# A graph-attention layer on one core: tile 2's mask moved from the tensor engine to POOL, the pair's DMA transposes issued earlier, masks made one step further ahead

## The chip, the cores and the metric

The kernel runs on 1 core of one Trainium2 chip. The metric is the device time in microseconds (us), the median of 3 runs.

## The reference

The inputs are x (8 batches, 1024 rows, 128 features, float32), adj (8, 1024, 1024, int32, with values 0 and 1 only) and four vectors a of 128 numbers. One layer is computed, followed by a residual and a layer norm:

```python
def _edge_scores(h, a_k):
    e = jnp.einsum('bid,bjd->bij', h * a_k[:, 0], h)
    return jax.nn.leaky_relu(e, negative_slope=LEAKY_SLOPE)
e_0 = _edge_scores(h, a_0)
...
scores = jnp.where(adj == 1, e_0, NEG_INF)
...
alpha = jax.nn.softmax(scores, axis=-1)
return jnp.einsum('bij,bjd->bid', alpha, h)
...
x = _layernorm(x + _L0_gnn_ref(x, adj, ...), axis=-1)
```

As adj holds only 0 and 1, the fast path of the kernel computes e_0 alone; a fault flag, looked at once at the end, would start a general path.

## The kernel before

The 8 batches times 1024 rows are 64 tiles of 128 rows, numbered g = 0 to 63; tile g belongs to batch b = g // 8. The program of each engine is written out by hand as one loop over steps g = 0 to 63 in which the stages of several tiles are interleaved, and semaphores tie the engines together. In step g:

- TensorE: `edges(g + 3)` (six matmuls of 512 columns at L525: the scaled rows of x against the rows of x, in pairs of float16 parts, into PSUM), `transposes(g + 1)` (eight float32 transposes of the probabilities, L594), `gather(g)` (24 matmuls, L669 to L672: transposed probabilities times `x_pair`).
- ScalarE: `slope(g + 3)` (L559, the leaky part into `sloped`), `split_high(g + 1)` (L603, high float16 part of the transposed probabilities), `exponentials(g + 2)` (L581), and one `normalise` (L745). In some steps `prepare_high` (L411) or `prepare_scaled` (L424) for the next batch.
- VectorE: `split_rest(g)` (L611, the low part, in two halves), `residual(g - 1)` (L685, writes y), moments and statistics, `merge(g + 2)` (L571: edges plus `sloped`, and the row's minimum). In some steps `prepare_rest` (L417), `prepare_scaled_rest` (L430) or `turn_squares` (L396).
- POOL: `add_mask(g + 3)` (L504: adds the tile's mask to `sloped`, both in SBUF), `make_mask(g + 5)` (L492: turns an adj tile into 0 or minus a huge number), and, twice in four steps, small operations for the layer norm (L718, L727, L732, L735).
- SP: the DMA queue. Its list is a loop over g = 6 to 63: `load_adj(g)` (L333), which waits until the mask of tile g - 6 is made, and after certain loads `turn_x` (L474, two DMA transposes that fill the slot of `x_pair` for a batch), `load_squares` (L359), `load_x` (L350) and `store_out` (L364). A wait in this list holds all that stands behind it.

Tiles for which the mask is added by TensorE instead (`masked_on_pe`, L495) are tiles 0 to `PLAIN - 1` and tile 63: two more matmuls, identity times mask, close the accumulation of `edges` (L533), and `merge` waits for `slope` alone. For all others `merge(g)` waits for `add_mask(g)` through the semaphore `masked_ready`.

x is needed in two layouts. `hT` (features on partitions) is prepared for batch b in the middle of batch b - 1 in halves of 512 columns (h = 2b and 2b + 1): `prepare_high`, `prepare_rest`, `prepare_scaled`, `prepare_scaled_rest`; the last of these raises `hT_ready`. For batch 1 the halves come from `prepare_transposes` on TensorE (L388), which for the second half waits until the first half is through. `x_pair` (rows on partitions) is then made from the first two parts of `hT` by the two DMA transposes of `turn_x(b)`; `gather` of a batch's first tile waits for them (`pair_landed`).

Ahead of its loop POOL makes the masks of tiles 0 to 4, with the split of the first x (L464) between those of tiles 2 and 3. Ahead of its loop TensorE runs edges of tiles 0, 1 and 2 and the transposes of tile 0, with some filler matmuls (L842).

Of the kernel before, what the change touches and what calls it, by code (L numbers as in the profile page):

```python
# [28 lines left out]
WARM_UP = 7  # L29
WARM_GAP = 6  # L30
ADJ_SLOTS = 6
MASK_SLOTS = 6
X_SLOTS = 3
ROW_SLOTS = 3
Q = 4
# [3 lines left out]
PREP = {"turn": (-3, 2), "high": (-2, 2), "rest": (-1, 3), "scaled": (0, 3), "scaled_rest": (1, 4)}  # L39
PE_MASKED = 0  # L40
PLACE = 256
PLAIN = 3


def gnn_layer(nc, x, adj, a_all, out):
    B, N, D = x.shape
    T = N // P
# [4 lines left out]
    with ctx:  # L52
        def sb(name, shape, dt=F32):
            return ctx.enter_context(nc.sbuf_tensor(name, shape, dt))
# [4 lines left out]
        def sem(name):  # L59
            return ctx.enter_context(nc.semaphore(name))  # L60
# [50 lines left out]
        G = B * T  # L111
# [10 lines left out]
        adj_in = sb("adj_in", [P, ADJ_SLOTS, N], I32)  # L122
        mask = sb("mask", [P, MASK_SLOTS, N], BF16)
        ident_bf = sb("ident_bf", [P, P], BF16)
# [43 lines left out]
        prep_rest_ready = sem("prep_rest_ready")  # L168
        prep_scaled_ready = sem("prep_scaled_ready")
        hT_ready = sem("hT_ready")  # L170
# [157 lines left out]
        def load_adj(sp, g):  # L328
            if g >= ADJ_SLOTS:

                sp.wait_ge(mask_ready, g - ADJ_SLOTS + 1)
            s = g % ADJ_SLOTS
            sp.dma_start(adj_in[:, s, :], adjg[g]).then_inc(adj_loaded[s], 16)  # L333

        def load_first_half(eng, k):

            h = slice(k * Q, (k + 1) * Q)
            eng.dma_start(x_raw[:, 0, h, 0:D], xd[0, :, h, :]).then_inc(first_loaded[k], 16)

        def load_first_adj(eng, k):  # L340

            c = slice(k * BANK, (k + 1) * BANK)
            eng.dma_start(adj_in[:, 0, c], adjg[0][:, c]).then_inc(first_adj_loaded[k], 16)

        def load_x(sp, b):
            if b >= X_SLOTS:

                sp.wait_ge(y_ready, (b - X_SLOTS + 1) * T)
            s = b % X_SLOTS
            sp.dma_start(x_raw[:, s, :, 0:D], xd[b]).then_inc(x_loaded[s], 16)  # L350

        def load_squares(sp, b):

            if b >= 4:

                sp.wait_ge(turned_ready, 2 * (b - 3))
            for a in range(D // SQUARE):
                rows = slice(a * SQUARE, (a + 1) * SQUARE)
                sp.dma_start(x_squares[rows, b % 2, :].rearrange("r (m c) -> r m c", c=SQUARE),  # L359
                             x[b, :, rows].rearrange("(m r) c -> r m c", r=SQUARE)).then_inc(squares_loaded[b % 2], 16)  # L360

        def store_out(sp, i):
            sp.wait_ge(out_ready, i + 1)
            sp.dma_start(outq[i], y_out[:, i % 2, :, :]).then_inc(out_stored[i % 2], 16)  # L364
# [101 lines left out]

        def turn_x(sp, b):

            sp.wait_ge(hT_ready, 2 * b + 2)
            if b >= 2:  # L470

                sp.wait_ge(pv_ready, (b - 1) * T)
            for part in range(2):
                sp.dma_start_transpose(x_pair[:, b % 2, :, (1 - part) * D:(2 - part) * D],  # L474
                                       hT[:, b % 2, part, :]).then_inc(pair_landed[b % 2], 16)
# [7 lines left out]
        def make_mask(pool, g):  # L483

            pool.wait_ge(adj_loaded[g % ADJ_SLOTS], 16 * (g // ADJ_SLOTS + (1 if g % ADJ_SLOTS else 0)))
            if g in range(MASK_SLOTS, MASK_SLOTS + PLAIN):

                pool.wait_ge(edges_ready, g - MASK_SLOTS + 1)
            if g >= MASK_SLOTS + PLAIN:

                pool.wait_ge(masked_ready, g - MASK_SLOTS - PLAIN + 1)
            pool.tensor_scalar(mask[:, g % MASK_SLOTS, :], adj_in[:, g % ADJ_SLOTS, :], -1.0, NO_EDGE,  # L492
                               ALU.add, ALU.mult).then_inc(mask_ready, 1)

        def masked_on_pe(g):  # L495

            return N if g < PLAIN or g == G - 1 else PE_MASKED

        def add_mask(pool, g):

            c = masked_on_pe(g)
            pool.wait_ge(sloped_ready, g + 1)
            pool.wait_ge(mask_ready, g + 1)  # L503
            pool.tensor_tensor(sloped[:, g % 2, c:N], sloped[:, g % 2, c:N], mask[:, g % MASK_SLOTS, c:N],  # L504
                               ALU.add).then_inc(masked_ready, 1)
# [56 lines left out]
        def merge(dve, g):  # L562
# [3 lines left out]
            else:  # L566
                dve.wait_ge(masked_ready, g - PLAIN + 1)
            if g >= ROW_SLOTS:
# [188 lines left out]
        def needs_general(eng):  # L757

            eng.wait_ge(flag_ready, 1)
            return eng.value_load(fault_flag[0:1, 0:1]) != 0  # L760

        @block.sync
        def _(sp):
            sp.dma_start(a_0[:, :], a_all[0]).then_inc(a_0_loaded, 16)
            load_first_half(sp, 1)
            load_first_adj(sp, 1)
            for g in range(1, 4):
                load_adj(sp, g)
            load_x(sp, 1)
            for g in range(4, ADJ_SLOTS):  # L770
                load_adj(sp, g)
            load_x(sp, 2)
            for k in range(KINDS):
                sp.dma_start(a_cols[:, k:k + 1], a_all[k]).then_inc(a_loaded, 16)
            for g in range(ADJ_SLOTS, G):
                load_adj(sp, g)
                if g % T == 0 and g // T - 1 in range(1, B - 1):
                    turn_x(sp, g // T - 1)
                if g % T == 1 and g // T + 1 in range(2, B):
                    load_squares(sp, g // T + 1)  # L780
                if g % T == 4 and g // T + 1 in range(X_SLOTS, B):
                    load_x(sp, g // T + 1)
                if g % Q == 3 and g >= 5 * Q:
                    store_out(sp, g // Q - 5)
            turn_x(sp, B - 1)
            for i in range(QUADS - 5, QUADS - 1):
                store_out(sp, i)
            sp.wait_ge(out_ready, QUADS)
            sp.dma_start(outq[QUADS - 1][:, 0:2, :], y_out[:, 1, 0:2, :]).then_inc(last_stored[0], 16)
            sp.wait_ge(last_out_ready, 2)  # L790
            sp.dma_start(outq[QUADS - 1][:, 3, :], y_out[:, 1, 3, :]).then_inc(last_stored[2], 16)
            sp.wait_ge(out_stored[0], 16 * QUADS // 2)
            sp.wait_ge(out_stored[1], 16 * (QUADS // 2 - 1))
            general_needed = needs_general(sp)
            for k in range(3):
                sp.wait_ge(last_stored[k], 16)
            with sp.If(general_needed):
                general_sync(sp)

        @block.gpsimd  # L800
        def _(pool):
            pool.memset(ident[:, :], 0.0).then_inc(ident_zeroed, 1)
            pool.memset(power[:, :], -0.5)
            pool.memset(ones[:, :], 1.0)
            pool.wait_ge(ident_zeroed, 1)
            pool.affine_select(out=ident[:, :], in_=ident[:, :], compare_op=ALU.not_equal, fill=1.0, base=0,
                               pattern=[[-1, P]], channel_multiplier=1).then_inc(ident_ready, 1)
            pool.wait_ge(ident_ready, 1)
            pool.tensor_copy(ident_bf[:, :], ident[:, :]).then_inc(consts_ready, 1)
            pool.memset(x_pair[:, :, :, 2 * D:2 * D + 2], X_SCALE)  # L810
            pool.memset(x_raw[:, :, :, D:D + 1], 0.0)
            pool.memset(faults[:, 3 * G + 1:3 * G + 2], float(G)).then_inc(ones_ready, 1)
            scale_first_x(pool)
            make_first_mask(pool, 0)
            make_first_mask(pool, 1).then_inc(mask_ready, 1)
            make_mask(pool, 1)
            make_mask(pool, 2)
            for k in range(2):
                rest_first_x(pool, k)
            make_mask(pool, 3)  # L820
            make_mask(pool, 4)
            for g in range(G):
                if g % Q == 2 and g >= Q:
                    variances(pool, g - Q - 2, Q, variance_ready)
                    inverse_std(pool, g // Q - 1, g - Q - 2, Q)
                if g % Q == 3 and g >= Q:
                    shifts(pool, g // Q - 1, g - Q - 3, Q)
                if g + 3 < G - 1:
                    add_mask(pool, g + 3)
                if g + 5 < G:  # L830
                    make_mask(pool, g + 5)
            inverse_std(pool, QUADS - 1, G - Q, 2)
            shifts(pool, QUADS - 1, G - Q, 2)
            inverse_std(pool, QUADS, G - 2, 1)
            inverse_std(pool, QUADS + 1, G - 1, 1)
# [179 lines left out]
```

## Time and profile before

| | |
|---|---|
| median of 3 runs | 249.43 us (249.34 to 249.51) |
| the profiled execution's own time | 249.2 us |
| its span, first to last instruction | 247.4 us |
| busy share of the span: TensorE matmul, weight load | 97%, 75% |
| VectorE, ScalarE, POOL | 91%, 94%, 90% |
| mean granted TensorE clock | 0.995 of full speed |

The profiled execution is one run; 1.8 us of its time lie outside the span. In the profile PE is the matmul side of TensorE, PEld its weight load, DVE is VectorE, ACT is ScalarE, SP issues the DMAs. Instructions are grouped by their line of the kernel (L504 is line 504). Times within the run count from the start of the span. Ends of matmuls are modelled, so that consecutive ones overlap; a new start right after the last issue is the surer mark. In a timeline a row's start plus its length is its end; in brackets stands the time that the engine idled before it and what ended the wait.

### The profile page before, as it was taken

Reading aid. Unit: us, or ns where it says so; the run is one execution under the profiler, and the core shown is the slowest. Engines: PE = TensorE matmul, PEld = TensorE weight load, DVE = VectorE, ACT = ScalarE, POOL = GpSimd, SP = SyncE. Lnnn points to the kernel's source line nnn. Section 1 sums busy time; section 2 is a strip of 40 time slices with the busy share of each in tenths; the row PEclk is TensorE's granted clock in tenths of the full one; section 3 lists DMA queues with packets and bytes.
Section 4 is the critical chain, followed back from the end, with each engine's and each line's share of the span. In section 5 each row is a group of like instructions: output and inputs, shape, how many; then the busy total and the mean of one; then the engine's idle time right before and its main releaser. Section 6 shows DMA issues by size and latency. Waiting matters only on the chain.

```text
span 247.4 us, 6843 instructions
## 1 busy us (share of the span) xinstructions
PE 239.8 (97%) x2478; PEld 185.4 (75%) x2478; DVE 224.9 (91%) x540; ACT 231.6 (94%) x291; POOL 221.5 (90%) x205
## 2 busy tenths in 40 slices
PE   8999999999999999999999999999999999999982
PEld 3467877787788778778877877887788778778872
DVE  0669999999999999999998999999999998898896
ACT  2899989999999999999999999999999999999893
POOL 2949789999999999999999999999999999999723
PEclk9999999999999999999999999999999999999997
DMA  6999945997498956998499975899669554920104
GB/s 183 367 355 267 289 159 181 206 222 247 126 258 172 331 170 197 253 182 279 168 231 226 238 244 188 203 180 317 196 165 249 157 172 152 185 66 4 42 3 127
DMA packets 66673, 49.21 MB, mean 199 GB/s; under 512 B 41936, under 2 KB 58320, under 8 KB 66640
## 3 DMA queue, kind: packets, MB, share of 16 engines
q1 hardware_dynamic: 65824, 48.18, 72.8%
q10 hardware_dynamic: 816, 0.59, 0.8%
q8 instruction: 20, 0.33, 0.5%
q14 instruction: 13, 0.11, 0.1%
HBM read 40.90 MB, written 4.19 MB: 182 GB/s over the span
## 4 chain that ended last, share of the span: by engine, by line
issue 46%; POOL 46%; DMA 3%; DVE 2%; PE 1%; POOLq 1%; SPq 1%; ACT 0%
POOL mask L492 24%; POOL sloped L504 16%; DMA adj_in<-in_adj 3%; POOL std_inv L727 2%; POOL neg_mean L732 1%; POOL variance L718 1%; POOL x_pair L464 1%; POOL shift L735 1%; DVE pT_lo L636 0%; DVE pT_lo L611 0%; DVE neg_scores L571 0%; POOLq L52 0%; PE ps_out L669 0%; ACT pT_hi L630 0%; POOLq L503 0%
## 5 line engine op out<-in xcount | busy, mean ns | idle before, releaser
L504 POOL TENSOR_TENSOR sloped<-sloped,mask 128x1024 f32<-128x1024 f32 x60 | 128.2, 2137 | 7.3 <-ACT sloped L559 6.5
L525 PE MATMUL ps_edge<-hT 128*128 128x512 f16 x378 | 91.8, 379 | 0.2
L669 PE MATMUL ps_out<-x_pair,pT_hi 128*128 128x129 f16 x504 | 88.5, 220 | 0.5 <-DVE y L685 0.2
L672 PE MATMUL ps_out<-x_pair,pT_lo 128*128 128x129 f16 x504 | 88.5, 220 | 0.0
L671 PE MATMUL ps_out<-x_pair,pT_hi 128*128 128x128 f16 x504 | 88.4, 219 | 0.0
L611 DVE SCALAR_TENSOR_TENSOR pT_lo<-ps_trans,pT_hi 128x512 f16<-128x512 f32 x124 | 79.4, 681 | 7.7 <-ACT pT_hi L603 6.4
L571 DVE CUSTOM_DVE_ANT_0 neg_scores<-ps_edge,sloped 128x1024 f32<-128x1024 f32 x64 | 77.6, 1213 | 5.7 <-POOL sloped L504 3.6
L581 ACT ACTIVATE probs<-neg_scores,row_min 128x1024 f32<-128x1024 f32 x64 | 73.8, 1154 | 0.1
L559 ACT ACTIVATE sloped<-ps_edge 128x1024 f32<-128x1024 f32 x64 | 65.7, 1026 | 6.4 <-PE ps_edge L525 4.0
L594 PEld LDWEIGHTS ps_trans<-ident,probs 128*128 128x128 f32 x496 | 56.6, 141 | 15.6 <-ACT probs L581 8.1
L492 POOL TENSOR_SCALAR mask<-adj_in 128x1024 bf16<-128x1024 int32 x63 | 65.8, 1044 | 0.6 <-DMA adj_in<-in_adj 0.5
L594 PE MATMUL ps_trans<-ident,probs 128*128 128x128 f32 x496 | 65.1, 274 | 0.2
L603 ACT ACTIVATE pT_hi<-ps_trans 128x1024 f16<-128x1024 f32 x62 | 63.5, 1023 | 0.0
L525 PEld LDWEIGHTS ps_edge<-hT 128*128 128x128 f16 x378 | 34.3, 98 | 31.1 <-issue 1.0
L669 PEld LDWEIGHTS ps_out<-x_pair,pT_hi 128*128 128x128 f16 x504 | 49.3, 98 | 1.8 <-DMA x_pair<-hT 1.0
L671 PEld LDWEIGHTS ps_out<-x_pair,pT_hi 128*128 128x128 f16 x504 | 49.3, 98 | 0.6
L672 PEld LDWEIGHTS ps_out<-x_pair,pT_lo 128*128 128x128 f16 x504 | 49.3, 98 | 0.0
L745 ACT ACTIVATE y_out<-y,shift,std_inv 128x128 f32<-128x128 f32 x62 | 29.9, 491 | 0.8 <-DMA out<-y_out 0.8
L685 DVE SCALAR_TENSOR_TENSOR y<-x_raw,ps_out 128x129 f32<-128x129 f32 x63 | 21.7, 345 | 0.0
L727 POOL TENSOR_TENSOR std_inv<-variance,power 128x4 f32<-128x4 f32 (+2 forms) x18 | 17.2, 953 | 4.2 <-DVE variance L718 3.0
L691 DVE BATCH_NORM_STATS2 stats<-y 128x6 f32<-128x128 f32 x64 | 18.6, 290 | 0.1
L696 DVE BATCH_NORM_AGGREGATE mean_var<-stats 128x2 f32<-128x6 f32 x64 | 11.0, 172 | 0.0
(75 smaller groups left out, 119.0 us busy)
## 6 DMA issues: line engine op xcount, KB each, us to landing
adj_in<-in_adj SPq DMA_DIRECT2D x63, 512.0 KB, 4.3
out<-y_out SPq DMA_DIRECT2D x15, 256.0 KB, 4.4
x_raw<-in_x SPq DMA_DIRECT2D x7, 512.0 KB, 7.2
x_squares<-in_x SPq DMA_DIRECT2D x24, 128.0 KB, 5.0
x_raw<-in_x ACTq DMA_DIRECT2D x1, 256.0 KB, 3.7
x_raw<-in_x SPq DMA_DIRECT2D x1, 256.0 KB, 4.8
adj_in<-in_adj ACTq DMA_DIRECT2D x1, 256.0 KB, 4.6
adj_in<-in_adj SPq DMA_DIRECT2D x1, 256.0 KB, 5.6
```

The costliest lines, as they stand in the source:

```text
L492: pool.tensor_scalar(mask[:, g % MASK_SLOTS, :], adj_in[:, g % ADJ_SLOTS, :], -1.0, NO_EDGE, ALU.add, ALU.mult).then_inc(mask_ready, 1)
L504: pool.tensor_tensor(sloped[:, g % 2, c:N], sloped[:, g % 2, c:N], mask[:, g % MASK_SLOTS, c:N], ALU.add).then_inc(masked_ready, 1)
L525: last = pe.matmul(z[:, c:c + BANK], hT[:, b % 2, kind, rows], hT[:, b % 2, m, c:c + BANK], start=start, stop=stop)
L559: act.activation(sloped[:, g % 2, :], ps_edge[:, g % 2, :], ACT.Relu, scale=(1.0 - SLOPE) / SLOPE).then_inc(sloped_ready, 1)
L571: dve.tensor_tensor_reduce(out=neg_scores[:, g % ROW_SLOTS, :], in0=ps_edge[:, g % 2, :], in1=sloped[:, g % 2, :], scale=-1.0 / E_SCALE, s ...
L581: act.activation(probs[:, g % ROW_SLOTS, :], neg_scores[:, g % ROW_SLOTS, :], ACT.Exp, bias=row_min[:, g:g + 1], scale=-1.0).then_inc(prob ...
L594: last = pe.transpose(ps_trans[:, j, :], probs[:, g % ROW_SLOTS, j * P:(j + 1) * P], ident[:, :])
L603: act.activation(pT_hi[:, g % 2, :], ps_trans[:, :, :].rearrange("p t d -> p (t d)"), ACT.Copy, scale=P_SCALE).then_inc(hi_ready, 1)
L611: dve.scalar_tensor_tensor(pT_lo[:, g % 2, half], ps_trans[:, k * Q:(k + 1) * Q, :].rearrange("p t d -> p (t d)"), P_SCALE, pT_hi[:, g % 2 ...
L669: pe.matmul(place[:, 0:D + 1], pT_hi[:, g % 2, pj], x_pair[:, b % 2, j, D:2 * D + 1], start=(j == 0), stop=False)
L671: pe.matmul(place[:, 0:D], pT_hi[:, g % 2, pj], x_pair[:, b % 2, j, 0:D], start=False, stop=False)
L672: last = pe.matmul(place[:, 0:D + 1], pT_lo[:, g % 2, pj], x_pair[:, b % 2, j, D:2 * D + 1], start=False, stop=(j == T - 1))
```

## The change

`PLAIN` goes from 3 to 2: tile 2 gets its mask from POOL like most tiles. POOL does that add ahead of its loop, behind mask 4, and then makes mask 5 there as well. In the loop it makes the mask of tile g + 6 in step g, for which `mask` has seven slots. SP issues `turn_x(b)` behind the load of adj tile 8b + 7 instead of 8b + 8, and its wait is now for `prep_rest_ready` (the two parts of `hT` that it reads) instead of `hT_ready` (all four).

```diff
-MASK_SLOTS = 6
+MASK_SLOTS = 7
...
-PLAIN = 3
+PLAIN = 2
...
         def turn_x(sp, b):
-            sp.wait_ge(hT_ready, 2 * b + 2)
+            sp.wait_ge(prep_rest_ready, 2 * b)
...
-                if g % T == 0 and g // T - 1 in range(1, B - 1):
-                    turn_x(sp, g // T - 1)
+                if g % T == T - 1 and g // T in range(1, B - 1):
+                    turn_x(sp, g // T)
...
             make_mask(pool, 4)
+            add_mask(pool, 2)
+            make_mask(pool, 5)
             for g in range(G):
...
-                if g + 5 < G:
-                    make_mask(pool, g + 5)
+                if g + 6 < G:
+                    make_mask(pool, g + 6)
```

On TensorE in the head, from the edges of tile 2 to the prepare transposes (`ps_edge` is the PSUM of the edges, `ident_bf` the identity), this stood before:

```order
L525 MATMUL ps_edge<-hT 128x512 [waits scores_ready,first_rest_ready]
L525 MATMUL ps_edge<-hT 128x512 x5
L533 MATMUL ps_edge<-mask,ident_bf 128x512 [waits mask_ready]
L533 MATMUL ps_edge<-mask,ident_bf 128x512
L594 MATMUL ps_trans<-ident,probs 128x128 [waits hT_ready,probs_ready]
L594 MATMUL ps_trans<-ident,probs 128x128 x7
L388 MATMUL ps_prep<-ident,x_raw 128x128 [waits hT_ready,x_loaded1,ones_ready]
```

and this stands now:

```order
L525 MATMUL ps_edge<-hT 128x512 [waits scores_ready,first_rest_ready]
L525 MATMUL ps_edge<-hT 128x512 x5
L594 MATMUL ps_trans<-ident,probs 128x128 [waits hT_ready,probs_ready]
L594 MATMUL ps_trans<-ident,probs 128x128 x7
L388 MATMUL ps_prep<-ident,x_raw 128x128 [waits hT_ready,x_loaded1,ones_ready]
```

The two mask matmuls are gone; the transposes follow the edges directly.

On SP around the transposes of batches 1 and 2 (`x_squares` and `x_raw` are loads of later x) this stood before:

```order
L333 DMA adj_in<-in_adj 128x1024 [waits mask_ready] x7
L474 DMA_TRANSPOSE x_pair<-hT 128x8x128 [waits hT_ready]
L474 DMA_TRANSPOSE x_pair<-hT 128x8x128
L333 DMA adj_in<-in_adj 128x1024 [waits mask_ready]
L359 DMA x_squares<-in_x 32x32x32 x4
L333 DMA adj_in<-in_adj 128x1024 [waits mask_ready] x3
L350 DMA x_raw<-in_x 128x8x128 [waits y_ready]
L333 DMA adj_in<-in_adj 128x1024 [waits mask_ready] x3
L364 DMA out<-y_out 128x4x128 [waits out_ready]
L333 DMA adj_in<-in_adj 128x1024 [waits mask_ready]
L474 DMA_TRANSPOSE x_pair<-hT 128x8x128 [waits pv_ready,hT_ready]
```

and this stands now:

```order
L333 DMA adj_in<-in_adj 128x1024 [waits mask_ready] x6
L474 DMA_TRANSPOSE x_pair<-hT 128x8x128 [waits prep_rest_ready]
L474 DMA_TRANSPOSE x_pair<-hT 128x8x128
L333 DMA adj_in<-in_adj 128x1024 [waits mask_ready] x2
L359 DMA x_squares<-in_x 32x32x32 x4
L333 DMA adj_in<-in_adj 128x1024 [waits mask_ready] x3
L350 DMA x_raw<-in_x 128x8x128 [waits y_ready]
L333 DMA adj_in<-in_adj 128x1024 [waits mask_ready] x3
L474 DMA_TRANSPOSE x_pair<-hT 128x8x128 [waits pv_ready,prep_rest_ready]
```

The transposes moved ahead of one adj load, and from batch 2 on also ahead of a store where one stands there. The pair of the last batch stays behind the loop.

On POOL at the end, the last adds and masks stood so:

```order
L504 TENSOR_TENSOR sloped<-sloped,mask 128x1024 [waits mask_ready,sloped_ready]
L492 TENSOR_SCALAR mask<-adj_in 128x1024 [waits masked_ready,adj_loaded2]
L718 TENSOR_TENSOR variance<-mean_var,eps_part 128x4 [waits eps_ready,moments_ready]
L727 TENSOR_TENSOR std_inv<-variance,power 128x4 [waits variance_ready]
L504 TENSOR_TENSOR sloped<-sloped,mask 128x1024 [waits mask_ready,sloped_ready]
L492 TENSOR_SCALAR mask<-adj_in 128x1024 [waits masked_ready,adj_loaded3]
L732 TENSOR_SCALAR neg_mean<-mean_var 128x4
```

and stand now so:

```order
L504 TENSOR_TENSOR sloped<-sloped,mask 128x1024 [waits mask_ready,sloped_ready]
L492 TENSOR_SCALAR mask<-adj_in 128x1024 [waits masked_ready,adj_loaded3]
L718 TENSOR_TENSOR variance<-mean_var,eps_part 128x4 [waits eps_ready,moments_ready]
L727 TENSOR_TENSOR std_inv<-variance,power 128x4 [waits variance_ready]
L504 TENSOR_TENSOR sloped<-sloped,mask 128x1024 [waits mask_ready,sloped_ready]
L732 TENSOR_SCALAR neg_mean<-mean_var 128x4
L735 TENSOR_TENSOR shift<-neg_mean,std_inv 128x4 [waits neg_mean_ready,std_ready]
```

The last mask (`adj_loaded3`) now stands a step earlier, so no mask stands between the adds of tiles 61 and 62.

## Rows read from the trace of the kernel before

**Rows 1.** Timeline of POOL, 12 to 24 us: start, length, line, operation.

```profile
13.12 2.20 POOL L492 TENSOR_SCALAR mask<-adj_in 128x1024 bf16<-128x1024 int32 x2
18.54 2.14 POOL L504 TENSOR_TENSOR sloped<-sloped,mask 128x1024 f32<-128x1024 f32 x1 [3.23 <-ACT sloped L559]
```

**Rows 2.** Timeline of TensorE in the head, 12 to 24 us.

```profile
12.16 1.46 PE L525 MATMUL ps_edge<-hT 128*128 128x512 f16 x6
...
13.46 0.59 PE L533 MATMUL ps_edge<-mask,ident_bf 128*128 128x512 bf16 x2
13.89 1.04 PE L594 MATMUL ps_trans<-ident,probs 128*128 128x128 f32 x8
...
23.23 0.63 PE L388 MATMUL ps_prep<-ident,x_raw 128*128 128x128 f32 x4
```

**Rows 3.** Timeline of ScalarE in the head, 12 to 15 us.

```profile
12.37 1.14 ACT L581 ACTIVATE probs<-neg_scores,row_min 128x1024 f32<-128x1024 f32 x1
14.09 1.02 ACT L559 ACTIVATE sloped<-ps_edge 128x1024 f32<-128x1024 f32 x1 [0.57 <-PE ps_edge L533]
```

**Rows 4.** Windows: length, busy us of PE, PEld, DVE, ACT, POOL; granted clock, DMA.

```profile
30.00:45.00 15.00, 15.00 (x169) 12.21 (x167) 14.28 (x36) 13.29 (x15) 14.03 (x13) 1.00 0.62 184
...
74.00:88.00 14.00, 14.00 (x152) 11.07 (x151) 13.69 (x34) 14.00 (x19) 13.77 (x13) 1.00 0.92 246
```

**Rows 5.** Timeline of POOL: the adds at equal places of five successive batches.

```profile
41.25 2.13 POOL L504 TENSOR_TENSOR sloped<-sloped,mask 128x1024 f32<-128x1024 f32 x1
...
69.98 2.14 POOL L504 TENSOR_TENSOR sloped<-sloped,mask 128x1024 f32<-128x1024 f32 x1
...
98.63 2.13 POOL L504 TENSOR_TENSOR sloped<-sloped,mask 128x1024 f32<-128x1024 f32 x1
...
127.39 2.13 POOL L504 TENSOR_TENSOR sloped<-sloped,mask 128x1024 f32<-128x1024 f32 x1
...
156.27 2.13 POOL L504 TENSOR_TENSOR sloped<-sloped,mask 128x1024 f32<-128x1024 f32 x1
```

**Rows 6.** Waits (total us, times, longest), and the first one in PEld's timeline.

```profile
PEld ps_out L669 <- DMA x_pair<-hT: 1.0, 3, 0.4
...
47.27 0.10 PEld L669 LDWEIGHTS ps_out<-x_pair,pT_hi 128*128 128x128 f16 x1 [0.36 <-DMA x_pair<-hT]
```

**Rows 7.** SP's timeline: batch 1's transposes; and the landing of all 14.

```profile
40.40 3.17 SPq L474 DMA_TRANSPOSE x_pair<-hT  x2
...
DMA to landing us min/median/max: 3.3/4.7/5.9
```

**Rows 8.** Timelines of the tail: POOL, ScalarE, VectorE, TensorE.

```profile
231.46 2.14 POOL L504 TENSOR_TENSOR sloped<-sloped,mask 128x1024 f32<-128x1024 f32 x1
...
229.34 1.03 ACT L559 ACTIVATE sloped<-ps_edge 128x1024 f32<-128x1024 f32 x1 [0.17 <-PE ps_edge L525]
...
233.64 1.23 DVE L571 CUSTOM_DVE_ANT_0 neg_scores<-ps_edge,sloped 128x1024 f32<-128x1024 f32 x1 [0.38 <-POOL sloped L504]
...
237.62 0.22 PE L669 MATMUL ps_out<-x_pair,pT_hi 128*128 128x129 f16 x1 [0.17 <-DVE y L685]
```

**Rows 9.** POOL's adds of line 504: shortest, median and longest in ns.

```profile
L504 POOL TENSOR_TENSOR sloped<-sloped,mask x60: 2130/2137/2147, 18.5 to 231.5; 128x1024 f32<-128x1024 f32 x60
```

**Rows 10.** DMA issues of adj tiles 5 (at 7.10) and 6 (at 13.23): us to landing.

```profile
adj_in<-in_adj SPq DMA_DIRECT2D x1, 512.0 KB, 8.4
...
adj_in<-in_adj SPq DMA_DIRECT2D x1, 512.0 KB, 5.6
```

**Rows 11.** Timeline of VectorE in the head, 17 to 24 us.

```profile
17.26 1.21 DVE L571 CUSTOM_DVE_ANT_0 neg_scores<-ps_edge,sloped 128x1024 f32<-128x1024 f32 x1
18.40 0.69 DVE L417 SCALAR_TENSOR_TENSOR hT<-ps_prep,hT 128x512 f16<-128x512 f32 x1
19.41 1.29 DVE L611 SCALAR_TENSOR_TENSOR pT_lo<-ps_trans,pT_hi 128x512 f16<-128x512 f32 x2 [0.32 <-ACT pT_hi L603]
...
22.33 0.75 DVE L430 SCALAR_TENSOR_TENSOR hT<-ps_prep,a_factor,hT 128x512 f16<-128x512 f32 x1
```

## The prediction

> **What bounds the kernel now.** I read three stages: the head (to about 41 us), the steady stage (to about 231 us) and the tail.
>
> The head first, in the timelines of the engines. POOL makes the masks of tiles 3 and 4 until 13.12 + 2.20 = 15.32, then stands idle for 3.23 us until ScalarE's slope of tile 3 is there [rows 1]. TensorE meanwhile ends tile 2's six edge products at 12.16 + 1.46 = 13.62, and its next two matmuls, which add tile 2's mask, take its place from 13.46 to 13.89, where the transposes of tile 0 follow [rows 2]. ScalarE has the exponentials of tile 0 out at 12.37 + 1.14 = 13.51 and then idles 0.57 us for those mask matmuls before slope(2) [rows 3]. So until about 17 us the two mask matmuls hold up TensorE and ScalarE, and POOL has room.
>
> The steady stage, by windows: from 30 to 45 us TensorE is busy 15.00 of 15 us and ScalarE 13.29; from 74 to 88 us TensorE and ScalarE are both busy 14.00 of 14, POOL 13.77 and VectorE 13.69 [rows 4]. No engine has slack of more than 2 per cent there. POOL's adds at equal places of successive batches of 8 tiles show the pace [rows 5]: 41.25, 69.98, 98.63, 127.39 and 156.27 give 28.73, 28.65, 28.76 and 28.88 us a batch. In this stage the gather of a batch's first tile waits three times for the DMA transposes that fill x_pair, 1.0 us in total; the first is 0.36 us at 47.27 [rows 6]. These transposes were issued at 40.40, the two taking SP 3.17 us, and land 3.3 to 5.9 us after issue [rows 7].
>
> The tail: ScalarE has slope(62) ready at 229.34 + 1.03 = 230.37, but POOL starts its add only at 231.46, and merge(62) on VectorE waits 0.38 us for it. TensorE's gather at 237.62 waits 0.17 us for VectorE's y, which is queued behind the late merges [rows 8].
>
> **The change, part by part.**
>
> *Tile 2's mask from TensorE to POOL.* Removed: two matmuls, 13.89 - 13.46 = 0.43 us of TensorE [rows 2]. Added: one add of 2.14 us on POOL (all 60 lie between 2130 and 2147 ns [rows 9]) and a wait of merge(2) for it. slope(2) can start at 13.62 + 0.04 = 13.66 instead of 14.09. The transposes of tile 0 are then held by the exponentials (13.51), not by the masks, and start near 13.6 instead of 13.89. So TensorE and ScalarE come about 0.3 us forward. The bounds are 0 and 0.43.
>
> POOL: the new add can start when mask(4) ends, near 15.3, and ends near 17.45. The new mask(5) follows until 18.45. Tile 5's adj was issued at 7.10 and landed 8.4 us later, at 15.5, and tile 6's at 13.23 + 5.6 = 18.83, ahead of its new place near 20.5 [rows 10]; no mask waits. add(3) then starts at about 18.45 against 18.54 before: the 3.23 us gap takes 2.14 + 1.04 = 3.18 us of work.
>
> VectorE is where some of the 0.3 us is lost. merge(2) starts at 17.26 now [rows 11] and at about 17.48 then, 0.2 late. Behind it wait prepare_rest (at 18.40) and split_rest(1), which now starts at 19.41 after 0.32 us of idling for ScalarE. With ScalarE 0.3 earlier, split_rest(1) may start 0.3 earlier by its input, but the queue gives 19.41 - 0.32 + 0.2 = 19.3 at worst and 19.2 by overlap: it comes 0.1 to 0.2 us forward. merge(3) and prepare_scaled_rest (at 22.33, ending 23.08) follow without a gap, and TensorE's prepare transposes at 23.23 wait for that one [rows 2, 11]. From there TensorE runs without a gap [rows 4]. I take **0.2 us** from the head; bounds 0 and 0.43.
>
> Here a rule speaks against the change. The Trainium skill, GPSIMD Engine Reference, section Engine selection, keeps two-input elementwise work off GpSimd because it is about twice as slow there. The trace agrees on the price (2.14 us against 0.43 of TensorE). By that rule alone the head would lose 1.7 us; by the row of the gap it loses nothing.
>
> *The pair's transposes sooner.* turn_x(b) stands behind one adj load less on SP, and that load waits for a mask that POOL now makes one step earlier: two POOL steps of 28.7 / 8 = 3.6 us, about 7 us. Its new wait, prepare_rest of both halves, is over earlier still (for batch 1 the second one runs near 26 us, the transposes would go out near 33), so nothing is queued behind a waiting SP. The three gather waits, 1.0 us of TensorE, go. Not all of that reaches the end: the batch with the 0.36 us wait took 28.73, the next one, without, 28.65, so the wait cost 0.08; 28.76 for the third gives 0.11. The fourth, also without a wait, took 28.88, so such differences come without a wait as well. I take 0.1 for each, **0.3 us**; bounds 0 and 1.0.
>
> *Masks one step further ahead.* A seventh mask slot; no instruction more. In the steady stage nothing is gained: POOL does one mask and one add a step as before. adj loads go out a step sooner. Their cover is six slots of 3.6 us against landings of 5.6 and 8.4 us in the crowded head [rows 10]; were it gone, POOL would stand for the lateness. At the end POOL's last mask is made a step sooner, so add(62) loses the 1.04 us mask [half of 2.20, rows 1] ahead of it and starts at slope(62)'s 230.4. merge(62) is then bound by VectorE's own queue, 0.38 us sooner; the split and y behind it follow, and the gather at 237.62 loses its 0.17 us wait [rows 8]. The last exponentials on ScalarE are not moved. I take **0.17 us**; bounds 0 and 0.38.
>
> **Sum.** 0.2 + 0.3 + 0.17 = 0.67 us less. The profiled execution took 249.2 us and would take 248.5; the median of the runs is 249.43, 0.23 above it, and gives 248.76, so 248.8.
>
> **The rivals.**
>
> *Absorbed, no change that shows (chance 0.27).* ScalarE is full from 74 to 88 us [rows 4] and the change takes no work from it; if it alone sets the pace, the pair waits were slack (the 28.88 without a wait speaks for it, 28.73 and 28.76 against 28.65 against it). Then only head and a part of the tail remain: 0.2 to 0.35, about 249.1. The Trainium skill says the same in Perfetto Trace Analysis, Identifying the Most-Contended Engine: what helps is work on the engine with the highest occupancy, here ScalarE by the row of 74 to 88 us beside TensorE.
>
> *Everything converts (0.08).* The head's 0.3, all 1.0 of the pair waits and 0.33 of the tail: 1.6 less, 247.8. For it speaks that TensorE is busy 14.00 of 14; against it the batch times.
>
> *Slower: merge(2) late (0.05).* The add on POOL takes the place of the matmuls on the path. The point is split_rest(1): it keeps its old 19.41 as long as merge(2) starts by 17.26 + 0.32 = 17.58, 0.1 after my 17.48. Each us beyond is a us on VectorE, the hT chain and TensorE. Were the add held up by its own length once more, it would end at 19.6, 2.0 late, less 0.3 and 0.17 elsewhere, +1.5, 250.9. Against it: the add's duration spreads by 17 ns over 60 [rows 9] and POOL is free at 15.3.
>
> **How the numbers follow.** Forecast 0.60, absorbed 0.27, everything 0.08, slower 0.05. The range goes from 248.1 (half way into the full conversion) to 249.4 (head and tail lost too). What a measurement of this kernel can tell from no change is about 0.2%, 0.5 us: below 248.93 is faster. My forecast lies 0.17 us beyond that, so I count 0.52 of its 0.60 as faster, with the 0.08: 0.60. Slower gets the 0.05 and 0.01 for chance, 0.06; the rest, 0.34, is the same.
>
> **What would show it.** Right: POOL's add(2) at about 15.3 and add(3) near 18.4; slope(2) at 13.66; TensorE's prepare transposes of half 3 near 23.0; no gather waiting for the transposes of x_pair, which go out near 33 us for batch 1; add(62) starting with slope(62); batches of about 28.65 us. Wrong: a VectorE wait at merge(2) that pushes split_rest(1) beyond 19.41; a mask waiting for its adj tile; batches of 28.75 or more without a gather's wait, which would be the absorbed case; SP standing in turn_x.

## The result, and the profile after

The changed kernel takes **248.99 us** (median of 9 runs, 248.77 to 249.26) against 249.81 us for the kernel before (9 runs, 249.34 to 251.48). The medians lie 0.82 us apart; the ratio on record is 0.9958, with a 95% interval of 0.9938 to 0.9978: faster by about 0.4%. In this comparison every run of the changed kernel is below every run of the kernel before. Ahead of the prediction the kernel before stood at 249.43 us, the median of its first 3 runs. One later execution of it, at a granted clock of 0.851, took 277.61 us; the ratios in this document leave it out.

The two profiled executions hardly differ: 249.26 us with a span of 247.5 after, 249.2 with 247.4 before. So the stages have to be read against a mark inside each trace. The mark for the head is the start of tile 2's edge products on TensorE, which the change can't move. It stands at 12.16 before [rows 2] and at 12.67 after.

*The head.* Timelines of the changed kernel, POOL first (start, length, engine, line, operation, idle time before it):

```profile
13.13 2.21 POOL L492 TENSOR_SCALAR mask<-adj_in 128x1024 bf16<-128x1024 int32 x2
15.30 2.13 POOL L504 TENSOR_TENSOR sloped<-sloped,mask 128x1024 f32<-128x1024 f32 x1
17.39 1.05 POOL L492 TENSOR_SCALAR mask<-adj_in 128x1024 bf16<-128x1024 int32 x1
18.75 2.14 POOL L504 TENSOR_TENSOR sloped<-sloped,mask 128x1024 f32<-128x1024 f32 x1 [0.31 <-ACT sloped L559]
```

Then TensorE:

```profile
12.67 1.46 PE L525 MATMUL ps_edge<-hT 128*128 128x512 f16 x6
14.08 1.09 PE L594 MATMUL ps_trans<-ident,probs 128*128 128x128 f32 x8
...
23.44 0.63 PE L388 MATMUL ps_prep<-ident,x_raw 128*128 128x128 f32 x4
```

Then ScalarE up to slope(2), and VectorE from merge(2) on:

```profile
12.88 1.14 ACT L581 ACTIVATE probs<-neg_scores,row_min 128x1024 f32<-128x1024 f32 x1
14.16 1.02 ACT L559 ACTIVATE sloped<-ps_edge 128x1024 f32<-128x1024 f32 x1
```

```profile
17.47 1.22 DVE L571 CUSTOM_DVE_ANT_0 neg_scores<-ps_edge,sloped 128x1024 f32<-128x1024 f32 x1
...
18.61 0.69 DVE L417 SCALAR_TENSOR_TENSOR hT<-ps_prep,hT 128x512 f16<-128x512 f32 x1
19.61 1.29 DVE L611 SCALAR_TENSOR_TENSOR pT_lo<-ps_trans,pT_hi 128x512 f16<-128x512 f32 x2 [0.32 <-ACT pT_hi L603]
...
22.54 0.75 DVE L430 SCALAR_TENSOR_TENSOR hT<-ps_prep,a_factor,hT 128x512 f16<-128x512 f32 x1
```

POOL's 3.23 us gap [rows 1] is now filled: add(2) from 15.30, mask 5, and 0.31 us of idling before add(3). ScalarE goes from exponentials to slope(2) without the 0.57 us wait of [rows 3]. From the edges of tile 2 to the last prepare transposes it was 23.23 - 12.16 = 11.07 us before [rows 2] and is 23.44 - 12.67 = 10.77 now: **0.30 us** won. merge(2) comes 4.80 us behind the mark, against 17.26 - 12.16 = 5.10 before [rows 11].

*The pair's transposes.* SP's timeline for batch 1, and the landing of all 14, as in [rows 7]:

```profile
33.57 3.21 SPq L474 DMA_TRANSPOSE x_pair<-hT  x2
...
DMA to landing us min/median/max: 3.7/4.4/6.3
```

They go out 6.83 us sooner than at 40.40 [rows 7]. In the changed kernel's waits no row names x_pair, where [rows 6] had three.

*The steady stage.* Windows of the same stretches as [rows 4], and POOL's adds that answer to [rows 5]:

```profile
30.00:45.00 15.00, 15.00 (x172) 12.29 (x170) 14.28 (x36) 13.30 (x15) 14.00 (x12) 1.00 0.90 241
74.00:88.00 14.00, 14.00 (x150) 10.85 (x147) 13.67 (x32) 14.00 (x19) 13.90 (x12) 1.00 0.87 229
```

```profile
41.47 2.14 POOL L504 TENSOR_TENSOR sloped<-sloped,mask 128x1024 f32<-128x1024 f32 x1
...
45.38 2.14 POOL L504 TENSOR_TENSOR sloped<-sloped,mask 128x1024 f32<-128x1024 f32 x1 [0.25 <-issue]
...
70.44 2.14 POOL L504 TENSOR_TENSOR sloped<-sloped,mask 128x1024 f32<-128x1024 f32 x1
...
99.10 2.14 POOL L504 TENSOR_TENSOR sloped<-sloped,mask 128x1024 f32<-128x1024 f32 x1
...
127.76 2.13 POOL L504 TENSOR_TENSOR sloped<-sloped,mask 128x1024 f32<-128x1024 f32 x1
```

The batches take 28.97, 28.66 and 28.66 us. The first holds a gap of 0.25 us in which POOL waited for nothing that the trace shows. The kernel before has a batch like it, the fourth of [rows 5] (28.88), in this profile and in all four others taken of it; the three kernels below that also hold both tile 2's mask on POOL and the earlier masks have it in the first batch. So the gap goes with the kernel, and the whole stage is a better measure than one batch. From the first add of these rows to add(61), the last but one on POOL, the kernel before takes 227.86 - 41.25 = 186.61 us and the changed kernel 228.07 - 41.47 = 186.60 us. In this pair of profiles the three waits that went are worth nothing that shows.

*The tail.* add(61) of the kernel before, for which [rows 8] have add(62):

```profile
227.86 2.13 POOL L504 TENSOR_TENSOR sloped<-sloped,mask 128x1024 f32<-128x1024 f32 x1
```

The changed kernel's POOL, VectorE and TensorE:

```profile
228.07 2.14 POOL L504 TENSOR_TENSOR sloped<-sloped,mask 128x1024 f32<-128x1024 f32 x1
...
230.67 2.14 POOL L504 TENSOR_TENSOR sloped<-sloped,mask 128x1024 f32<-128x1024 f32 x1
```

```profile
233.37 1.21 DVE L571 CUSTOM_DVE_ANT_0 neg_scores<-ps_edge,sloped 128x1024 f32<-128x1024 f32 x1
```

```profile
236.57 1.09 PE L621 MATMUL ps_edge<-ident,probs 128*128 128x128 f32 x8 [0.84 <-ACT probs L581]
```

add(62) follows add(61) after 2.60 us, and merge(62) waits for nobody, where it waited 0.38 us. TensorE still stands 0.84 us for the last exponentials. From the start of add(61) to the final count of faults on VectorE (at 245.22, and at 245.15 in the kernel before) it is 17.15 us, against 17.29: about **0.15 us** won.

### The profile page after: what moved, and what is told of

It is laid out like the page before. It is cut to its first block, busy times and chain, and to the rows that moved or that the text cites. A ratio compares the mean times of both kernels' runs of the same rounds, so it can differ in the third digit from the quotient of the medians.

```text
span 247.5 us, 6838 instructions
## 1 busy us (share of the span) xinstructions
PE 240.0 (97%) x2474; PEld 185.3 (75%) x2476; DVE 224.7 (91%) x540; ACT 232.0 (94%) x291; POOL 223.7 (90%) x206
## 4 chain that ended last, share of the span: by engine, by line
PE 80%; issue 8%; POOL 6%; ACT 3%; DVE 2%; POOLq 0%; ACTq 0%
PE ps_edge L525 29%; PE ps_trans L594 19%; PE ps_out L669 9%; PE ps_out L672 9%; PE ps_out L671 9%; POOL mask L492 3%; PE ps_out L844 2%; POOL sloped L504 2%; ACT probs L581 1%; DVE pT_lo L636 1%; ACT sloped L559 1%; POOL std_inv L727 1%; PE ps_edge L542 1%; PE ps_edge L533 1%; DVE neg_scores L571 0%
## 5 line engine op out<-in xcount | busy, mean ns | idle before, releaser
L504 POOL TENSOR_TENSOR sloped<-sloped,mask 128x1024 f32<-128x1024 f32 x61 | 130.4, 2138 | 4.3 <-ACT sloped L559 4.0
```

## The experiments

In the first set, each of the three edits was made alone on the kernel before, and a plain copy of that kernel was timed beside them. Each ratio is to the kernel before, timed in the same set.

**The copy (c_before)**: no edit.

> The kernel before against itself, for the spread of this measurement. Every theory: ratio 1.000 within 0.002. If its executions spread over more than 1 us, its profile should show where: the start of the head (TensorE's clock, the first loads) or the gathers' waits for the pair's transposes.

Measured: 249.86 us against 249.78 for the same kernel, ratio 1.0022 [1.0001, 1.0044], just outside the 0.002 that was expected and with an interval that leaves out 1. Executions of this one kernel lie here between 249.2 and 252.3 us, so a ratio near 0.998 is no finding by itself. The profiled execution was a quick one, 249.38 us, and so doesn't show where the others lose time.

**Only the transposes sooner (e_turn)**

```diff
-            sp.wait_ge(hT_ready, 2 * b + 2)
+            sp.wait_ge(prep_rest_ready, 2 * b)
...
-                if g % T == 0 and g // T - 1 in range(1, B - 1):
-                    turn_x(sp, g // T - 1)
+                if g % T == T - 1 and g // T in range(1, B - 1):
+                    turn_x(sp, g // T)
```

> Only the transposes sooner (placed and released as in the change; masks and tile 2 as before). My theory: the three gather waits go, batches of 28.66 us between equal adds of POOL instead of 28.73 to 28.76, 0.25 us less in all. Absorbed rival: the waits go and the time stays within 0.1 us. Full conversion: 1.0 us less.

Measured: 249.28 us, ratio 0.998 [0.9968, 0.9992]. The transposes of batch 1 go out at 36.96, 3.44 us sooner and so about one POOL step, and no gather waits for the pair. The head (11.06 us) and the tail are as before. Its batches are 28.64, 28.64, 28.64, 28.88, 28.73 and 28.64 us: the fifth takes 28.73 without a wait. The kernel before has 28.73 there too (156.27 to 185.00), with its third wait, of 0.29 us, in it: that wait cost nothing.

**Only tile 2's mask on POOL (e_tile2)**

```diff
-PLAIN = 3
+PLAIN = 2
...
             make_mask(pool, 4)
+            add_mask(pool, 2)
```

> Only tile 2's mask on POOL (no mask made ahead, transposes as before). My theory: 0.2 us less; slope(2) starts with the end of tile 2's edge products, prepare transposes of half 3 come 0.2 to 0.3 us forward against the start of tile 2's edges; the gather waits stay. Slower rival: merge(2) waits for the add and split_rest(1) comes later than before; 0 or more.

Measured: 249.21 us, ratio 0.9971 [0.9949, 0.9993]. From the edges of tile 2 (12.32) to the prepare transposes (23.09) it is 10.77 us, 0.30 less than before. merge(2) starts at 17.29, 4.97 us behind the mark and so 0.17 later than in the full change. VectorE ends prepare_rest at 19.12 and starts split_rest(1) at 19.27, 6.95 us behind the mark, against 6.94 in the full change: it idles 0.15 us there, where [rows 11] have 0.32. So that idle time covered the lateness of 0.17 whole. The gathers still wait for the pair, 0.26, 0.47 and 0.61 us. The median is 0.57 us below the kernel before, though the trace shows 0.30 us won and nothing else: the rest isn't explained.

**Only the masks ahead (e_ahead)**

```diff
-MASK_SLOTS = 6
+MASK_SLOTS = 7
...
+            make_mask(pool, 5)
...
-                if g + 5 < G:
-                    make_mask(pool, g + 5)
+                if g + 6 < G:
+                    make_mask(pool, g + 6)
```

> Only the masks one step further ahead (mask of tile 5 made in POOL's gap, tile 2's mask on TensorE). My theory: nothing in the head and the steady stage; add(62) starts 1.0 us sooner after add(61), the end comes 0.15 us sooner. Rival: adj tiles arrive late for the earlier masks, or nothing moves at the end because ScalarE's last exponentials set it; 0.

Measured: 249.18 us, ratio 0.9971 [0.9955, 0.9987]. add(61) to add(62) takes 2.59 us, and the way from add(61) to the count of faults 17.13: the tail's gain is this edit's. The transposes go out at 37.02 although their place in SP's list is the old one, and no gather waits. So two of the single edits remove the waits, and the three gains of the medians, 0.50, 0.57 and 0.60 us, can't be added up.

The second set was made on the changed kernel, and one on the kernel before.

**The change with the transposes at their old place (e_noturn)**: the diff of e_turn the other way round.

> The change with turn_x put back to its old place and its old wait. The run with only the masks ahead had no gather waiting for the pair although turn_x stood in its old place: the earlier masks alone bring the adj loads, and turn_x behind them, a step forward. So my theory now: no waits, transposes of batch 1 issued near 37 us, and the time of the change within 0.1 us, 0.8 us less than before. Rival (the placement itself is needed): waits return and 0.25 us or more of the gain is lost.

Measured: 248.93 us, ratio 0.9966 [0.994, 0.9991] to the kernel before (249.94 us in this set); its transposes go out at 37.12, and no gather waits. Its median is not to be told from the full change: with masks one step ahead, the new place in SP's list adds nothing to it. One of its 12 executions took 251.25 us, where none of the change's 9 took more than 249.26. No trace of that one was kept, so whether the new place guards against such an execution stays open.

**Tile 2's add behind mask 5 (e_addlate)**, which brings about what the slower rival describes:

```diff
             make_mask(pool, 4)
-            add_mask(pool, 2)
             make_mask(pool, 5)
+            add_mask(pool, 2)
```

> The change with POOL making mask(5) ahead of add(2): the add ends about 1.05 us later, near 18.4. The prediction's slower rival gives the point, merge(2) starting 0.32 us after its old start, and from there 1 us per us: merge(2) near 18.5, split_rest(1) 0.9 later than before, the prepare transposes of half 3 about 1.2 us later than in the change; 1.2 us more than the change, 0.4 us more than before. If merge(2) has cover elsewhere: the time of the change.

Measured: 250.18 us (249.9 to 250.28), ratio 1.0004 [0.998, 1.0027], so 1.2 us above the change and above e_addfirst of the same set (249.0). VectorE's timeline of this kernel:

```profile
18.56 1.23 DVE L571 CUSTOM_DVE_ANT_0 neg_scores<-ps_edge,sloped 128x1024 f32<-128x1024 f32 x1 [1.11 <-POOL sloped L504]
...
20.31 1.28 DVE L611 SCALAR_TENSOR_TENSOR pT_lo<-ps_trans,pT_hi 128x512 f16<-128x512 f32 x2
```

The mark stands at 12.56. merge(2) comes 6.00 us behind it, 1.20 later than in the change, and waits 1.11 us for POOL. split_rest(1) comes 7.75 behind it, 0.81 later than in the change. The same 0.8 reaches the sixth add in the loop. The trace shows no more than these 0.8 of the 1.2 us; the profiled execution, at 249.9, was the quickest of the ten. So the add costs nothing while it fits into the gap, and past VectorE's 0.32 us of idling nearly all of it comes through: merge(2) is 0.90 us later behind the mark than in the kernel before, split_rest(1) 0.50.

**Tile 2's add ahead of mask 4 (e_addfirst)**

```diff
-            make_mask(pool, 4)
             add_mask(pool, 2)
+            make_mask(pool, 4)
```

> The change with add(2) ahead of mask(4) as well, so that it starts with slope(2). If merge(2) were late in the change by its add: up to 0.1 us less. If merge(2) follows split_rest(0) anyway, as in the profile of the change (17.47 with no idle before it): the same; POOL's masks then end later and add(3) starts up to 0.4 us later, which its slack before add(5), 1.15 us, takes up. Against it: add(3) late by 0.4 delays merge(3) and loses up to 0.2 us.

Measured: 249.0 us, ratio 0.9962 [0.9938, 0.9986], the same as the change. The mark is at 12.18, add(2) at 14.78 and merge(2) at 16.98, 4.80 behind the mark as in the change; but add(3) starts 6.72 us behind the mark, at 18.90, against 6.08 in the change, merge(3) comes 0.15 us later with it, at 21.07, and the prepare transposes stand 10.93 us behind the mark instead of 10.77.

**The transposes one load later (e_turnlate)**, on the kernel before:

```diff
-                if g % T == 0 and g // T - 1 in range(1, B - 1):
+                if g % T == 1 and g // T - 1 in range(1, B - 1):
```

> The kernel before with turn_x one adj load later (batches 1 to 6), that is one POOL step of 3.6 us: gathers wait 3.6 us more, about 3.9 us six times. Batches in the traces so far: waits of 0.26 and 0.31 us cost nothing, 0.36 us 0.08, 0.47 us 0.2, so a wait costs what it has over about 0.27 us. By that: 6 x 3.6 = 22 us more, 271. If the stage had more slack than that (ScalarE alone sets the pace): clearly less, under 15 us.

Measured: 278.12 us in one execution, 7 us above what was expected. The gathers wait 3.58, 3.37, 3.98, 3.49, 4.85 and 3.19 us, 22.4 in all, and the batches take 33.44, 33.43, 34.02, 33.52, 34.90 and 31.58 us, against 28.65. Five batches lose 1.2 to 1.4 us more than their wait, the last one 0.26 us less. Windows of this kernel behind the first gap (the first and the third line), the second and the last one (columns as in [rows 4]):

```profile
51.00:53.40 2.40, 2.40 (x24) 2.40 (x25) 0.00 (x0) 0.00 (x0) 0.55 (x1) 0.50 1.51 169
85.00:88.00 3.00, 3.00 (x18) 1.90 (x17) 1.46 (x4) 0.00 (x0) 0.00 (x0) 0.50 1.33 200
56.00:60.00 4.00, 4.00 (x49) 3.32 (x48) 3.02 (x8) 4.00 (x7) 3.56 (x4) 1.00 0.08 32
219.90:222.30 2.40, 2.40 (x30) 1.81 (x31) 0.79 (x4) 0.00 (x0) 0.95 (x1) 1.00 0.55 179
```

Behind the first gap, in which TensorE had stood 3.34 us, the granted clock is 0.50, the lower level of 1.2 GHz, until it is 1.00 again. It is 0.50 behind the next four gaps too: from 85 to 88 us, 119 to 122, 153.1 to 156.1 and 187.2 to 190.2. Behind the last one, of 2.95 us, it is 1.00. Three microseconds at half speed are 1.5 us of work, about the size of the excess, which so goes with this clock.

**Three more profiled executions of the kernel before (look1, look2, look3)**, since e_turn's median had gained 0.5 us where the profile of before had waits worth 0.2.

> The kernel before once more, profiled. Its executions spread from 249.2 to 252 us, those of a kernel whose pair comes sooner only from 249.0 to 249.6. Theory (the waits for the pair are what spreads): in an execution whose time is over 250.0 us the first VectorE instruction on the pair waits more than 0.36 us in several of the six batches, and those batches are longer than 28.65 us by the wait less 0.27 us; in one under 249.5 us the waits sum to about 1 us as in the profile of before. Rival (the spread sits elsewhere): an execution over 250.0 us has the same waits of 0.2 to 0.4 us, and its loss lies in the head (edges of tile 2 start after 12.7 us) or in POOL's issue gaps.

> The same look a second time, with the same two readings: waits for the pair that sum to well over 1 us where the execution is over 250.0 us (theory), or waits as in the profile of before and the loss elsewhere (rival).

> The same look a third time, with the same two readings: waits for the pair well over 1 us in sum where the execution is over 250.0 us, or the loss elsewhere.

Measured: 250.74, 253.03 and 250.29 us. Both readings hold, each for a part. The waits first: one row of TensorE's weight loads from look1, one from look2, and the longest from look3.

```profile
106.16 0.10 PEld L669 LDWEIGHTS ps_out<-x_pair,pT_hi 128*128 128x128 f16 x1 [1.53 <-DMA x_pair<-hT]
```

```profile
166.02 0.10 PEld L669 LDWEIGHTS ps_out<-x_pair,pT_hi 128*128 128x128 f16 x1 [1.53 <-DMA x_pair<-hT]
```

```profile
134.59 0.10 PEld L669 LDWEIGHTS ps_out<-x_pair,pT_hi 128*128 128x128 f16 x1 [0.89 <-DMA x_pair<-hT]
```

Over the stage as above, up to add(61), the three take 187.78, 187.86 and 187.52 us. The kernel before took 186.61 in the profile shown ahead of the prediction, and 186.42 in c_before; e_turn, without a wait, takes 186.38. So the pair's waits cost 1.1 to 1.5 us in these executions, where they cost 0.0 to 0.2 in the profiles read before.

The rest of look2's time is the head. TensorE's first transposes wait for the first x there:

```profile
4.66 0.63 PE L376 MATMUL ps_prep<-ident,x_raw 128*128 128x128 f32 x4 [0.40 <-DMA x_raw<-in_x]
...
6.84 0.78 PE L376 MATMUL ps_trans<-ident,x_raw 128*128 128x128 f32 x4 [1.33 <-DMA x_raw<-in_x]
```

The mark stands at 14.68 instead of 12.16, 2.52 us that no edit here touches. The later start, 6.84 against 6.01, is 0.83 us of this. The rest is lost behind it, where the granted clock is 0.50 in look2 and 1.00 in the profile of before; the window of look2 (columns as in [rows 4]):

```profile
7.30:10.60 3.30, 3.30 (x10) 1.27 (x9) 1.97 (x3) 2.65 (x4) 3.30 (x5) 0.50 1.02 394
```

In look1 the mark is at 12.51, in look3 at 12.33.

What a wait of the weight loads costs can now be read over a wide span, from batches that hold one wait and not POOL's gap:

| kernel, batch | wait, us | batch, us | over 28.65 |
|---|---|---|---|
| look1, first | 0.31 | 28.67 | 0.02 |
| before, first | 0.36 | 28.73 | 0.08 |
| look2, first | 0.44 | 28.82 | 0.17 |
| e_tile2, third | 0.47 | 28.86 | 0.21 |
| look3, first | 0.79 | 29.17 | 0.52 |
| look1, third | 1.53 | 29.94 | 1.29 |

Each costs its length less about 0.26 us. ScalarE's timeline in look1, behind the wait of 1.53 us, shows why:

```profile
106.21 1.15 ACT L581 ACTIVATE probs<-neg_scores,row_min 128x1024 f32<-128x1024 f32 x1
107.25 0.49 ACT L745 ACTIVATE y_out<-y,shift,std_inv 128x128 f32<-128x128 f32 x1
109.02 1.02 ACT L559 ACTIVATE sloped<-ps_edge 128x1024 f32<-128x1024 f32 x1 [1.28 <-PE ps_edge L525]
```

ScalarE has no idle time in the rows ahead of it and then stands 1.28 us for the edges behind that gather. TensorE ran about a quarter of a microsecond ahead of ScalarE; that much of a wait is slack, and the rest is lost. TensorE's own starts agree. In the batch of look1 without a wait it makes small pauses near 77.5, 78.8 and 83.3 us, of 0.06, 0.08 and 0.05 us beyond the usual distance of its starts; in the batch with the wait of 1.53 us these are gone.

## Why the prediction held, and where it didn't

The sign, the places and the time (248.8 forecast, 248.99 measured) held, but the sum came out through terms of other sizes. The gain is 0.82 us against the 0.67 forecast; the time is nonetheless 0.2 us above the forecast, as the median of the kernel before moved from 249.43 (3 runs) to 249.81 (9 runs).

*Head, forecast 0.2, measured 0.30 us.* add(2) starts at 15.30 as said, and slope(2) and the prepare transposes, less the 0.51 us by which this head began later, at 13.65 and 22.93, as said (13.66 and near 23.0); add(3) at 18.75 waits for its slope, which is late by the same head. The step that failed is VectorE's queue: 19.3 "at worst" and 19.2 "by overlap" for split_rest(1), where the change, less the same 0.51 us, has it at 19.10. In e_tile2 merge(2) did wait for POOL's add and came 0.17 us later behind the mark than in the change, and nothing of it came through. In the change it was not late at all, as the mark stood 0.51 us later and POOL's masks did not. With a mark at 12.16 and POOL as in the change, merge(2) at 17.47 would be 0.5 us behind the change's 4.80, more than the 0.32 covers; so a head of about 0.1 us would be left there, but no execution showed it. That the mark stood later in the executions traced is luck.

The add on POOL took 2.13 us, and the matmuls that it replaced 0.43 of TensorE. e_addfirst, the change and e_addlate show when this price is paid: not in the gap, but by 0.8 us once the add lies a mask too late. The rule from the Trainium skill (GPSIMD Engine Reference, Engine selection) that a two-input operation is about twice as slow on GpSimd compares it with VectorE, not with TensorE as the prediction had it. The nearest row here agrees roughly: VectorE's merge, with two inputs of the same size, took 1.21 us [rows 11].

*The transposes sooner, forecast 0.3 us, bounds 0 to 1.0.* The three waits went, but the term is the one most in error. In the profile from which it was worked out they cost 0.2: 0.08 and 0.11 as read, and nothing for the third, which was put at 0.1 like the others without its batch being read. In other executions of the kernel before they cost 1.1 to 1.5 us, above the bound, which was taken from one execution. The median gain of e_turn, 249.78 - 249.28 = 0.5 us, lies between.

That ScalarE sets the pace, the mechanism of the absorbed rival, is right up to 0.26 us a wait and wrong beyond. "No engine has slack of more than 2 per cent" holds about for 74 to 88 us, where VectorE has 2.2; from 30 to 45 us ScalarE has 11 [rows 4]. The Trainium skill (Perfetto Trace Analysis, Identifying the Most-Contended Engine) advises to optimize the engine with the highest occupancy first, which the prediction read as ScalarE. Read so, the short waits agree with it, and the wait of 1.53 us, which cost 1.29 though it was TensorE's, does not.

The "two POOL steps" held (6.83 us), but one would have done: e_turn and e_ahead, with one each, have no wait, and e_noturn is as quick as the change.

*Masks ahead, forecast 0.17 us, measured 0.15.* The tail went by its steps, and in the steady stage no mask waited and the mask itself won nothing, as said. The mask's 1.04 us, given there as half of 2.20, is the mean length of POOL's masks on the page of the profile (1044 ns); the step from add(61) to add(62) fell by 1.00. The second part of its worth, the pair, had been put down to the edit beside it alone.

*The sum.* 0.30 + 0.15 from head and tail leave 0.82 - 0.45 = 0.37 us of the measured gain for the pair, between its 0.2 at most in the quick profiles and its 1.1 to 1.5 in others. The 0.37 is what is left over and was seen in no trace; in the two profiles shown, head and tail are the whole gain. The 0.3 was worked out from one execution, and that it comes near the 0.37 is luck.

*The slower rival* did not occur, but its mechanism is real: e_addlate pays it at nearly the price given, 0.50 of the 0.58 us past the 0.32 us of cover. *Everything converts* is out for the short waits.

Left open: why the transposes take longer in some executions. In look1 SP needed 4.38 us to issue the two of the third batch, against 3.24 in the profile of before, with a store and an x load around them in both; which of them is the cause was not tried. Nor is it settled why e_tile2, which keeps the old place, had only 1 of 12 executions above 250 us, where the copy of before had 5 of 12 and e_turn none of 11.

## What to carry to other kernels

A wait that one profile shows as 0.3 us and harmless may be a margin that just holds: take the profile of several executions before you price it, and move such a transfer by a step even where the waits seem slack. Where two engines are both full, the one that leads by a little turns that lead into slack; what a wait exceeds it by is lost one for one. Work put into another engine's gap is free only up to the next deadline, so note what stands ahead of it and behind it in that engine's list: one mask in front of the add cost 0.8 us in the trace and 1.2 us in the median.

## What the runs showed of the hardware that was not expected

TensorE's granted clock fell to 0.50 behind a gap of 3.34 us in the loop and stayed at 1.00 behind gaps of 2.95 and of 1.30 us (look1, 106.16). The five longer waits of e_turnlate, with 3 us and more at 0.50 behind each, cost 1.2 to 1.4 us beyond their length. In look2's head it fell to 0.50 behind a gap of only 1.33 us.

The start of the head moves between executions by the first float32 transposes (0.66 us for the second four in before at 6.01, 1.08 in the changed kernel at 6.09) and, in look2, by the landing of the first x and the clock behind it. For the kernel before alone, with nothing changed, the mark stands between 12.16 and 14.68 us.
